# Loads on one queue in the sequence of need, three normalisations on another engine, new instruction orders

### What does this kernel compute?

```python
x = x + ln(attention(ln(x)))    # 16 heads, 32 random features: exp(phi - |x|^2/2), linear attention over a sequence
x = x + ln(mixing(ln(x)))       # sigmoid(xr @ Wr) * (relu(xk @ Wk)^2 @ Wv), xr and xk mix a row with the row before
x = x + ln(recurrence(ln(x)))   # h = sigmoid(u @ Wl + bl) * h + u @ Wb, then h @ Wc + u * Dp
x = x + ln(experts(ln(x)))      # router: best 2 of 8; silu(x @ wg) * (x @ wu) @ wd, and shared experts
```

### What does the change do?

The host lays x, the output and the down weights out by partition, so that a block is one run of 2 KB in each of 128 partitions. ScalarE issues no load any more. SyncE issues all of them: the first two blocks of x with the constants, half of the rotation table for each block, then the small weights; later blocks of x and the expert weights stand between the swaps. VectorE's first statistics wait for x alone. ScalarE calls one `Exp` as its first work. The entry normalisations of B, C and R are done by `normalise` on VectorE in place of `normalise_act` on ScalarE. All engines' lists of calls have a new order in fill, steps and drain; the numbering of the steps is shifted by one block, and the same calls remain otherwise.

```diff
 @block.sync
-            load_x(sp, 0, 1, l_x[0])
+            load_x(sp, 0, l_x[0])
             sp.dma_start(cst[:, 0:C_COS], consts[:, 0:C_COS]).then_inc(l_consts, 16)
             sp.dma_start(wqkv_sb[:, :], wqkv).then_inc(l_consts, 16)
-            sp.dma_start(cst[:, C_COS:C_N], consts[:, C_COS:C_N]).then_inc(l_rope, 16)
+            load_x(sp, 1, l_x[1])
+            sp.dma_start(rope_part(cst, 0), rope_part(consts, 0)).then_inc(l_rope[0], 16)
...
+            sp.dma_start(rope_part(cst, 1), rope_part(consts, 1)).then_inc(l_rope[1], 16)
-            load_x(sp, 1, 2, l_x[1])
-            load_x(sp, 2, 3, l_x[2])
+            load_x(sp, 2, l_x[2])
...
+            def load_next(b):
+                if b > 3:
+                    sp.wait_ge(l_x[3], 16 * (b - 3))
+                if b > 2:
+                    load_x(sp, b, l_x[3])
...
             def fill():
+                load_next(1)
+                load_next(2)
                 a_swap_sp(sp, 0, 0)
                 a_swap_sp(sp, 0, 1)
+                load_next(3)
                 a_swap_sp(sp, 1, 0)
                 a_swap_sp(sp, 1, 1)
+                load_next(4)
+                load_next(5)
                 a_swap_sp(sp, 2, 0)
+                load_next(6)
                 a_swap_sp(sp, 2, 1)
+                load_gate()
                 a_swap_sp(sp, 3, 0)
+                a_swap_sp(sp, 3, 1)
+                load_down()
                 load_up()
-                a_swap_sp(sp, 3, 1)
...
 @block.scalar
-            act.wait_ge(l_consts, 32)
-            act.dma_start(wstage[:, :], wg).then_inc(l_gate, 16)
-            act.dma_start(wd_sb[:, 0:NJ - 1, :],
-                         wd[0:(NJ - 1) * P, :].rearrange("(j p) d -> p j d", p=P)).then_inc(l_down, 16)
-            act.dma_start(wd_sb[0:LAST, NJ - 1, :], wd[(NJ - 1) * P:HF, :]).then_inc(l_down, 16)
-            load_x(act, 3, NB, l_x[3])
             act.wait_ge(s_prep, 1)
+            act.activation(warm[:, NB:NB + 1], mhalf[:, 0:1], ACT.Exp)
...
-                normalise_act(act, Bp, nb, 0, xnb)
-                normalise_act(act, C, ncx, 0, xnc)
-                normalise_act(act, R, nr, 0, xnr)
...
 @block.vector
-            dve.wait_ge(l_consts, 32)
...
                 a_stats(0)
+                a_stats(1)
                 sorf_map()
-                a_stats(1)
-                small_weights()
+                a_cat_dve(dve, 0, 0)
                 a_stats(2)
-                a_cat_dve(dve, 0, 0)
                 a_cat_dve(dve, 0, 1)
...
+                normalise(dve, Bp, nb, 0, xnb)
...
+                normalise(dve, C, ncx, 0, xnc)
...
+                normalise(dve, R, nr, 0, xnr)
```

More of the change, by code:

```diff
@@ L86, in build @@
         mhalf = sb("mhalf", [P, 8])
-        warm = sb("warm", [P, NB])
-        l_consts, l_rope = sem("l_consts"), sem("l_rope")
+        warm = sb("warm", [P, NB + 1])
+        l_consts = sem("l_consts")
+        l_rope = [sem(f"l_rope{i}") for i in range(2)]
         l_x = [sem(f"l_x{i}") for i in range(4)]
@@ L416, in a_cat_dve @@
             pos = par * TB
-            if first(b) and n == 0:
-                dve.wait_ge(l_rope, 16)
+            if b < BPS and n == 0:
+                dve.wait_ge(l_rope[b], 16)
             dve.wait_ge(a_raw, 2 * b + n + 1)
@@ new lines, in fill @@
+                x_chunk_pool(pool, 0, 4)
+                x_chunk_pool(pool, 0, 5)
+                root(pool, C.ymv, C.yrs, nyc.m, nyc.r, nyc.n, 2)
+                x_chunk_pool(pool, 0, 6)
+                root(pool, Bp.ymv, Bp.yrs, nyb.m, nyb.r, nyb.n, 3, 4 * LN_EPS)
+                add_residual(pool, A, 4, tmpa)
+                x_chunk_pool(pool, 0, 7)
+                x_chunk_pool(pool, 0, 8)
+                add_residual(pool, Bp, 3, tmpb)
+                add_residual(pool, C, 2, tmpc)
@@ new lines, in fill @@
+                x_chunk_pool(pool, 0, 9)
+                root(pool, Bp.mv, Bp.rs, nb.m, nb.r, nb.n, 4)
+                x_chunk_pool(pool, 0, 10)
+                root(pool, C.mv, C.rs, ncx.m, ncx.r, ncx.n, 3)
+                x_chunk_pool(pool, 0, 11)
+                root(pool, R.mv, R.rs, nr.m, nr.r, nr.n, 2)
+                x_chunk_pool(pool, 0, 12)
+                x_chunk_pool(pool, 0, 13)
+                root(pool, X.ymv, X.yrs, nx.m, nx.r, nx.n, 0)
+                c_skip_pool(pool, 3)
@@ L1115, in steady @@
+                root(pool, A.ymv, A.yrs, nya.m, nya.r, nya.n, 5)
+                root(pool, C.ymv, C.yrs, nyc.m, nyc.r, nyc.n, 3)
+                x_chunk_pool(pool, 1, 3)
             def steady(i):
                 if has(i + 1):
[L1117 to L1123, removed]
@@ L1136, in steady @@
[L1136 to L1146, removed]
@@ L1147, in steady @@
[L1147 to L1153, removed]
+                    x_chunk_pool(pool, i + 1, 4)
+                    x_chunk_pool(pool, i + 1, 5)
+                if has(i + 5):
+                    add_residual(pool, A, i + 5, tmpa)
+                if has(i + 4):
+                    root(pool, Bp.ymv, Bp.yrs, nyb.m, nyb.r, nyb.n, i + 4, 4 * LN_EPS)
@@ new lines, in steady @@
+                    add_residual(pool, C, i + 3, tmpc)
+                if has(i + 1):
+                    x_chunk_pool(pool, i + 1, 8)
+                if has(i + 4):
+                    add_residual(pool, Bp, i + 4, tmpb)
+                if has(i + 1):
+                    x_chunk_pool(pool, i + 1, 9)
+                    x_chunk_pool(pool, i + 1, 10)
+                if has(i + 4):
+                    root(pool, C.mv, C.rs, ncx.m, ncx.r, ncx.n, i + 4)
+                if has(i + 1):
+                    x_chunk_pool(pool, i + 1, 11)
@@ new lines, in steady @@
+                if has(i + 3):
+                    root(pool, R.mv, R.rs, nr.m, nr.r, nr.n, i + 3)
+                if has(i + 1):
+                    x_chunk_pool(pool, i + 1, 12)
+                    x_chunk_pool(pool, i + 1, 13)
+                    root(pool, X.ymv, X.yrs, nx.m, nx.r, nx.n, i + 1)
+                if has(i + 4):
+                    c_skip_pool(pool, i + 4)
+                if has(i):
+                    add_residual(pool, X, i, tmpx)
+                if has(i + 6):
+                    root(pool, A.ymv, A.yrs, nya.m, nya.r, nya.n, i + 6)
@@ L1188, in drain @@
+                if has(i + 2):
+                    x_chunk_pool(pool, i + 2, 3)
+                if has(i + 4):
+                    root(pool, C.ymv, C.yrs, nyc.m, nyc.r, nyc.n, i + 4)
+            def drain():
                 x_chunk_pool(pool, 13, 4)
@@ new lines, in fill @@
+                x_chunk_act(act, 0, 1)
+                x_chunk_act(act, 0, 2)
+                x_chunk_act(act, 0, 3)
+                apply(act, C, nyc, 1, yc, tmpc)
+                c_gates_act(act, 2)
+                a_y_act(act, 4)
+                x_chunk_act(act, 0, 4)
+                r_weights_act(act, 0)
+                x_chunk_act(act, 0, 5)
+                a_xt_act(act, 6)
+                x_chunk_act(act, 0, 6)
+                b_key_act(act, 3)
+                x_chunk_act(act, 0, 7)
@@ new lines, in fill @@
+                b_gate_act(act, 3)
+                apply(act, A, nya, 4, ya, tmpa)
+                a_raw_act(act, 6, 0)
+                apply(act, C, nyc, 2, yc, tmpc)
+                r_hi_act(act, 1)
+                x_chunk_act(act, 0, 8)
+                apply(act, Bp, nyb, 3, yb, tmpb)
+                x_chunk_act(act, 0, 9)
+                x_chunk_act(act, 0, 10)
+                normalise_act(act, A, na, 7, xna)
+                a_values_act(act, 6)
+                x_chunk_act(act, 0, 11)
@@ new lines, in fill @@
+                a_squares_q_act(act, 5)
+                a_squares_k_act(act, 6)
+                x_chunk_act(act, 0, 12)
+                r_logits_act(act, 1)
+                a_raw_act(act, 6, 1)
+                x_chunk_act(act, 0, 13)
+                a_keys_act(act, 6)
+                r_exp_act(act, 1)
+                b_shift_act(act, 4)
+                a_query_act(act, 5)
+                c_front_act(act, 3)
+                x_chunk_act(act, 1, 0)
+                x_y_act(act, 0)
+                a_squares_q_act(act, 6)
@@ new lines, in fill @@
+                c_gates_act(act, 3)
+                r_weights_act(act, 1)
+                x_chunk_act(act, 1, 1)
+                x_chunk_act(act, 1, 2)
+                a_y_act(act, 5)
+                silu_table(act)
+                x_chunk_act(act, 1, 3)
+                b_key_act(act, 4)
+                a_xt_act(act, 7)
+                x_chunk_act(act, 1, 4)
+                x_chunk_act(act, 1, 5)
+                b_gate_act(act, 4)
+                apply(act, A, nya, 5, ya, tmpa)
+                a_raw_act(act, 7, 0)
@@ new lines, in fill @@
+                apply(act, X, nx, 0, yx, tmpx)
+            def steady(i):
+                if has(i + 2):
+                    r_hi_act(act, i + 2)
+                if has(i + 1):
+                    x_chunk_act(act, i + 1, 6)
+                    x_chunk_act(act, i + 1, 7)
```

(224 more changed lines are left out.)

796 lines of the change are left out of this document (272 added, 524 removed).

### What does the profiler show before the change?

How to read it: one execution, slowest core, us unless ns; L and a number is a source line. 1 busy time by engine, 2 the same in 40 slices (tenths; PEclk the granted TensorE clock), 3 DMA queues, 4 the chain that set the end, 5 groups by cost and what they waited for, 6 DMA issues and landing times.

```text
span 921.5 us, 20198 instructions
## 1 busy us (share of the span) xinstructions
PE 848.8 (92%) x7172; PEld 681.2 (74%) x7172; DVE 621.2 (67%) x1983; ACT 594.3 (64%) x1243; POOL 566.4 (61%) x777
## 2 busy tenths in 40 slices
PE   2567767999999999999999999999999999999995
PEld 1445445687878878787878878787878788888885
DVE  2356656868778786868778786868686766664352
ACT  2456676666676766677676866676776766755242
POOL 1144484385775758485775759483866676856555
PEclk9898877999999999999999999999999999999998
DMA  9401000000000001000000000000000000000001
GB/s 262 121 25 52 24 12 24 1 13 13 13 13 24 14 1 36 1 24 14 24 13 25 13 7 31 2 24 13 24 25 1 12 2 12 12 1 13 1 1 35
DMA packets 21093, 22.55 MB, mean 24 GB/s; under 512 B 2432, under 2 KB 14848, under 8 KB 20864
## 3 DMA queue, kind: packets, MB, share of 16 engines
q1 hardware_dynamic: 17376, 16.05, 5.4%
q10 hardware_dynamic: 3616, 5.21, 2.0%
HBM read 8.67 MB, written 4.19 MB: 14 GB/s over the span
## 4 chain that ended last, share of the span: by engine, by line
PE 87%; ACT 4%; POOL 2%; issue 2%; DVE 1%; DMA 1%; ACTq 1%; SPq 0%; POOLq 0%; DVEq 0%
PE bank L928 22%; PE bank L905 7%; PE bank L907 6%; PE bank L906 6%; PE bank L910 6%; PE bank L911 6%; PE bank L912 6%; PE bank L230 3%; PE bank L313 3%; PE bank L380 2%; PE bank L718 2%; PE bank L393 2%; PE bank L609 2%; PE bank L338 2%; PE bank L398 2%
## 5 line engine op out<-in xcount | busy, mean ns | idle before, releaser
L972 POOL TENSOR_TENSOR wstage<-gu,cw 128x512 f32<-128x512 f32 x176 | 224.2, 1283 | 152.3 <-DVE gu L960 109.9
L945 ACT ACTIVATE sil<-bank 128x512 f32<-128x512 f32 (+1 forms) x224 | 133.6, 596 | 162.8 <-PE bank L907 158.3
L928 PEld LDWEIGHTS bank<-wd_sb,wstage 128*128 128x128 f32 (+1 forms) x1792 | 222.7, 191 | 18.3 <-issue 5.5
L928 PE MATMUL bank<-wd_sb,wstage 128*128 128x128 f32 (+1 forms) x1792 | 228.4, 275 | 0.0
L960 DVE TENSOR_TENSOR gu<-bank,sil 128x512 f32<-128x512 f32 x176 | 118.6, 685 | 130.6 <-POOL wstage L972 63.7
L905 PE MATMUL bank<-xh,wg_lo 128*128 128x512 f32 (+1 forms) x224 | 107.5, 480 | 0.0
L907 PE MATMUL bank<-xh,wg_hi 128*128 128x512 f32 (+1 forms) x224 | 88.5, 395 | 0.0
L906 PE MATMUL bank<-xl,wg_hi 128*128 128x512 f32 (+1 forms) x224 | 88.3, 394 | 0.0
L910 PE MATMUL bank<-xh,wu_lo 128*128 128x512 f32 (+1 forms) x224 | 88.3, 394 | 0.0
L911 PE MATMUL bank<-xl,wu_hi 128*128 128x512 f32 (+1 forms) x224 | 88.2, 394 | 0.0
L912 PE MATMUL bank<-xh,wu_hi 128*128 128x512 f32 (+1 forms) x224 | 88.1, 394 | 0.0
(11 more groups left out here) (190 smaller groups left out, 1896.6 us busy)
## 6 DMA issues: line engine op xcount, KB each, us to landing
swapped<-k_lin SPq DMA_DIRECT2D x32, 128.0 KB, 2.1
swapped<-q_lin SPq DMA_DIRECT2D x32, 128.0 KB, 2.0
out<-xres SPq DMA_DIRECT2D x16, 256.0 KB, 2.5
cst<-consts SPq DMA_DIRECT2D x1, 1024.0 KB, 8.2
wstage<-wg ACTq DMA_DIRECT2D x1, 880.0 KB, 8.0
wstage<-wu SPq DMA_DIRECT2D x1, 880.0 KB, 4.9
wd_sb<-wd ACTq DMA_DIRECT2D x1, 832.0 KB, 10.8
xres<-x SPq DMA_DIRECT2D x3, 256.0 KB, 9.3
```

Source lines behind the costliest of these rows:

```text
L928: ins = pe.matmul(banks[4][:, i * P:(i + 1) * P], src[:, i * P:(i + 1) * P], wd_sb[0:m, j, :], start=(k == 0 and i == 0), stop=True, skip_ ...
L945: act.activation(sil[0:m, k % 2, :], banks[gate_bank(k)][0:m, :], ACT.Silu).then_inc(x_sil, 1)
L972: pool.tensor_tensor(gc[:, k % 3, :], gu[:, j % 2, :], cw[:, par, :], ALU.mult).then_inc(x_gc, 1)
```

### What were the times without the change?

| what | value |
|---|---|
| time, median of three | 917.8 us (917.08 to 920.57) |
| profiled execution, its own time | 923.32 us |
| its span in the trace | 921.5 us |
| TensorE matmul, busy | 848.8 us, 92% of the span |
| VectorE, busy | 621.2 us, 67% |
| ScalarE, busy | 594.3 us, 64% |
| GpSimd, busy | 566.4 us, 61% |
| granted TensorE clock, mean | 0.97 |
| bytes moved by DMA | 22.55 MB |

### Did it help?

Run time went down by 1.1%.

The changed kernel took 907.4 us (median, 907.14 to 910.04) and the kernel before 917.8 us (917.08 to 920.57) on the same chip: a ratio of 0.9888, 95% interval 0.986 to 0.9915. It is faster by 10.4 us, half of the 21 us that were forecast. Timed a second time beside the kernel before, the changed kernel took 912.7 us (907.03 to 915.94) against 919.1 us, a ratio of 0.993 (0.990 to 0.9959): 6.4 us faster. Single executions go with the TensorE clock that was granted: 907.0 and 907.2 us at a mean clock of 0.985, 914.0 to 915.9 us at 0.974 to 0.976.

What follows compares the result with a forecast made beforehand. TensorE was taken to bound the kernel from about 200 us on, so only the fill could move: 8, 4, 3 and 6 us sum to 21 us off 917.8 us, giving 897 us, range 879 to 912 us.

Steps and rivals of the forecast that it cites:

- The start: First block's loads and key swap: normalisation at about 7.5 us gains 8 us, later blocks loaded behind the swaps 4 us.
- The rest of the fill: Fill after the first keys: normalisations 0.8 us shorter on perhaps four links, 3 us; freer ScalarE with new orders, 6 us.
- No matmul is added or removed, so this part should keep its length: From about 200 us on, TensorE bounds the kernel, and the length of this part was expected not to change.
- about 3 us more in 100: VectorE's added load in the bound part from taking over 48 block normalisations, said to fit beside its 76.32 us busy.
- strongest way to the other side: VectorE's longer queue holds up TensorE 11 us over 730 us, late expert weights undo the start's gain: 925 us; slower 0.08.
- A second term: Block normalisation estimated at 0.9 us on VectorE against 1.65 us on ScalarE, making fill links some 0.8 us shorter.

### Why the prediction had the way right and the size wrong

**The main cause of the gain is the loads.** The bundle of new loads (one queue, another sequence and layout, statistics freed from the weights, an early `Exp`) on the old orders took 912.0 us against 919.4, 7.3 us less. With this bundle alone undone in the changed kernel it took 928.0 us against 919.1, 8.9 us more than the kernel before and 15.3 us more than the changed kernel in its second timing (912.7 us). The first key features come at 18.3 us in the changed kernel, 20.0 us with the loads alone, 30.4 us with the loads undone and 32.4 us before. **The main cause that only half of the forecast came** is that TensorE, which bounds the kernel from about 200 us on (the bound part), began to wait there: 6.2 us between 200 and 800 us.

**The start, forecast at 12 us, was read rightly.** The prediction took 8 us from the earlier first normalisation, since ScalarE was issuing loads while the block's statistics lay ready, and 4 us from swaps that no longer share the queues with later blocks. The first normalisation moved from 15.46 to 7.01 us (8.5 us, 1.28 us of it a table load of ScalarE, which the prediction did not name and the early `Exp` took to the front), the swap of the first keys became 5.0 us shorter, and the first key features came 14.1 us earlier. From the issue of the swap's second half to VectorE's product with it, it took 7.05 us before and also with the loads undone, and 2.07 us in the changed kernel and also with the loads alone.

**The rest of the fill, forecast at 9 us, came near in the profiles, in part by luck.** The first expert matmul marks the end of the fill. It moved from 168.8 to 146.4 us in the profiled executions, 22.4 us against the 21 us that the prediction had for start and fill together. But the kernel before was profiled in a slow execution (923.32 us, where the timed ones took 917.08 to 920.57 us), and two other profiles with the new fill, at a lower granted clock, have 152.3 and 152.6 us, 16 us ahead. An estimate from the medians is lower: the gain of 10.4 us, and 7.1 to 9.2 us net that the two profiles of the changed kernel lost behind the fill, make a lead of 17.5 to 19.6 us; with the 6.4 us of the second timing it is 13.5 to 15.6 us. After the start's 14.1 us that leaves 0 to 5.5 us for this term. The prediction's reason for the 9 us, shorter links through the normalisations on VectorE and a freer ScalarE, is not borne out as it stood: with the normalisations moved into the old order the first expert matmul came at 161.7 us, against 159.3 us with the loads alone. How much is due to the new orders without the move was not tried.

**The step that failed: "No matmul is added or removed, so this part should keep its length".** The prediction put the bound part's change at nothing. The matmuls stayed the same, but TensorE began to wait. Between 200 and 800 us its idle time rose from 0.6 to 6.7 us, and the period of a block from 51.4 to 51.6 us to 52.2 to 52.4 us. The prediction asked whether VectorE's added work fits into its idle time, as a share of busy time, and it did fit: VectorE went from 449 us to 479 us busy in these 600 us, 5 us in 100. (The prediction's "about 3 us more in 100" does not follow from its own figures: 48 normalisations of 0.9 us in some 740 us are near 6 us in 100.) What mattered was where in VectorE's queue the work stood. The mixing normalisation and one expert chunk came in front of the router scores, and the scores and that chunk empty two PSUM banks that TensorE's next key features need: up to 0.76 us of standstill a block, in the eight blocks in which attention still runs. With both put ahead of the normalisation, and nothing else changed, the idle time fell to 1.0 us at the same VectorE load (482 us), the time from the first to the last expert matmul fell from 745.1 to 739.5 us (737.8 us before), and at like clocks the kernel took 901.5 us in place of 907.0 and 907.2 us, and 908.5 us in place of 914.0 to 915.9 us. This is the loss that the prediction named only as its strongest way to the other side, at 11 us over the bound part; it came to 6 us, without making the kernel slower in all. The 925 us that it gave for this way do not follow from its terms either: 897 us with 11 us and the start's 12 us given back are 920 us.

**A second term was mis-sized.** VectorE's normalisation of a block was estimated at 0.9 us, with no row for it, against 1.65 us on ScalarE. Its four passes took 1.11 us where no 128x512 operation of GpSimd ran beside them, and 1.38 us (mixing) and 2.05 us (recurrence) at one place of the changed kernel's bound part where GpSimd worked beside them. So a link became shorter by 0.5 us at best, where 0.8 us had been counted on, and at times it became longer.

**The sum, in the profiled executions:** 22.4 us gained up to the first expert matmul; 6.2 us given back in waits of the bound part; up to 2.2 us because the first 13.6 us of expert work now ran at a mean clock of 0.84, where they had run at 1.00 (in a second profile of the changed kernel they ran at 1.00, and from the first to the last expert matmul it was 2.1 us less); about 1 us that was not taken apart; 0.2 us gained after the last expert matmul. That leaves 13.2 us (921.5 to 908.3 us of span). The medians of the timed comparison are 10.4 us apart; the kernel before was profiled in an execution 5.5 us above its median, the changed kernel in one 2.6 us above, which accounts for the difference.

### What carries over to other kernels?

When one engine bounds the steady part, work moved to another engine is not free because that engine has idle time: look at which of its calls release a buffer to the bounding engine, and keep the moved work behind them, the more so when the moved call may have to wait itself. When a start is being shortened, ask of each early operation what it truly needs, and take off the engine every issue that stands in front of its first computation; here the new loads as a whole were what gained. And when several changes come together, time each without the others: here the loads alone gained 7.3 us, and the rest without the loads lost 8.9 us.

### What did the runs show of the hardware that was not expected?

**The same program gets different clocks in its fill.** The changed kernel and the one with only the scores moved have the same program up to the end of the fill. Busy times by stretch, first of the changed kernel, then of the one with the scores moved:

```profile
40.00:60.00 20.00, 14.25 (x194) 8.33 (x186) 11.66 (x33) 13.46 (x27) 7.58 (x14) 1.00 0.25 86
...
100.00:120.00 20.00, 15.44 (x190) 11.34 (x188) 16.65 (x65) 10.82 (x24) 16.27 (x29) 0.76 0.00 1
```

```profile
40.00:60.00 20.00, 14.43 (x186) 8.40 (x178) 11.45 (x32) 11.80 (x27) 7.35 (x13) 0.91 0.26 86
...
100.00:120.00 20.00, 14.00 (x112) 12.25 (x115) 14.02 (x61) 9.22 (x20) 11.36 (x20) 0.59 0.00 0
```

Between 40 and 60 us the granted clock was 1.00 in one and 0.91 in the other, after nearly the same work (13.8 and 13.9 us of matmuls between 20 and 40 us); between 100 and 120 us it was 0.76 and 0.59, that is, more or less of the stretch at the lower of the two levels (1.2 of 2.4 GHz). From 200 to 800 us it was 1.00 in every profile. In seven executions of the changed kernel on one chip the mean clock ran from 0.974 to 0.985 and the time from 915.9 to 907.0 us. The whole time thus spreads by 1%, about as much as the change is worth, and a difference of 5 us is best told between executions at like clocks. What sets the clock in one execution was not found.

**A VectorE pass can last as long as a GpSimd operation beside it.** The normalisation's passes read and write SBUF only and took 312 to 369 ns for the router, but up to 1275 and 1285 ns in mixing and recurrence, as long as GpSimd's 128x512 product (1280 ns at the median). In the run with the normalisations in the old order, four passes that began 0.40 us into 2.53 us of GpSimd products took 2.74 us. The second of them, beside the second product:

```profile
517.79 1.30 POOL L973 TENSOR_TENSOR wstage<-gu,cw 128x512 f32<-128x512 f32 x1
517.85 1.32 DVE L211 TENSOR_SCALAR xnb<-xres,nb_r 128x128 f32<-128x128 f32 x1
```

The first pass took 0.97 us and the second 1.32 us, and each ended about 0.1 us after the product beside it; the third and fourth, behind the products, took 0.35 and 0.34 us. The Trainium skill, page "SBUF — State Buffer", section "SBUF: two separate sides", says that VectorE and GpSimd share a pair of ports which the one that starts first holds for its whole instruction, when VectorE's operation uses both ports; the durations here agree, though no run here shows the ports themselves.
